# Both token halves interleaved behind the last loop of a decoder layer

## The diff under test

Only the phase behind the last loop is touched. On TensorE the first half's T2 moves ahead of the last O, and the query products of tiles 0 and 1 move ahead of the second half's T2; those of tiles 2 and 3 stay behind the last Q. On VectorE the first half is normed among the second half's additions, at norm 1 and at norm 2; the first half's division moves ahead of the second half's maxima, and the first half's mean square and expert input move ahead of the second half's norm. GpSimd and ScalarE get the order that goes with it: GpSimd takes the factor of the first half's mean square ahead of the second half's norm 2, and ScalarE copies the first half's transposed expert input before it squares the second half.

```diff
--- before.py
+++ after.py
@@ -340,7 +340,6 @@
         head = both("Y") + both("O")
         tail = ([("B", 0, 0), ("C", 0, 0)] + steps[0:2] + tiles_of("N", 0) + steps[2:3] + tiles_of("N", 1) +
                 steps[3:4] + [("G", 0, 0)] + steps[4:] + [("CT", 0, c) for c in halves])
-        rows_in = [job for c in halves for kind in ("T2", "Q") for job in tiles_of(kind, c)]
         attend = [job for c in halves for kind in ("PT", "V") for job in tiles_of(kind, c)]
         first_jobs = both("T") + x_jobs(range(CT)) + z_head + tail
         between_jobs = ([("ZL", 0, 0)] + tiles_of("Y", 0) + [("ZL", 1, 0)] + tiles_of("Y", 1) + both("O") + tiles_of("T2", 0) +
@@ -349,7 +348,7 @@
                         [("N", 0, c) for c in halves] + steps[4:5] + [("G", 0, 0)] + steps[5:] + [("TN", 0, 0), ("C", 0, 0)] +
                         both("TN")[1:] + [("CT", 0, c) for c in halves])
 
-        alone_jobs = head + rows_in + attend + tail
+        alone_jobs = head[:-1] + tiles_of("T2", 0) + head[-1:] + tiles_of("Q", 0) + tiles_of("T2", 1) + tiles_of("Q", 1) + attend + tail
 
         def banks_of(with_c):
 
@@ -835,9 +834,11 @@
                     for c in halves:
                         last_product(b, c)
                 else:
-                    for n in (1, 2, 3):
-                        for c in halves:
-                            norm_scale(n, r, c)
+                    for c in halves:
+                        norm_scale(1, r, c)
+                    for c in halves:
+                        norm_scale(2, r, c)
+                        norm_scale(3, r, c)
 
             def between(ph):
                 r, b, n_row = ph.c_row, ph.a_row, ph.n_row
@@ -1666,25 +1666,31 @@
                     add_to_stream("O", 0)
                     ph.wait_taken(dve, ("O", TH - 1, 0))
                     norm_stats(ph, 1, xt, 0)
-                    add_to_stream("O", 1)
+                    add_tile("O", 4)
+                    add_tile("O", 5)
                     norm_apply(ph, 1, xt, xn_c, xn_c_ready, 0)
+                    add_tile("O", 6)
+                    add_tile("O", 7)
                     ph.wait_taken(dve, ("O", TT - 1, 0))
                     norm_stats(ph, 1, xt, 1)
                     score_max(0)
                     norm_apply(ph, 1, xt, xn_c, xn_c_ready, 1)
+                    divide(0)
                     score_max(1)
-                    divide(0)
                     divide(1)
                     add_to_stream("V", 0)
                     ph.wait_taken(dve, ("V", TH - 1, 0))
                     norm_stats(ph, 2, xt, 0)
-                    add_to_stream("V", 1)
+                    add_tile("V", 4)
                     norm_apply(ph, 2, xt, xc16, x16_ready, 0)
+                    add_tile("V", 5)
+                    add_tile("V", 6)
+                    mean_square(0)
+                    add_tile("V", 7)
                     ph.wait_taken(dve, ("V", TT - 1, 0))
                     norm_stats(ph, 2, xt, 1)
-                    mean_square(0)
+                    expert_input(0)
                     norm_apply(ph, 2, xt, xc16, x16_ready, 1)
-                    expert_input(0)
                     mean_square(1)
                     expert_input(1)
                     route_scores(ph)
@@ -2130,9 +2136,12 @@
                     if job[0] == "Y":
 
                         continue
+                    if job == ("T2", 0, 1):
+                        query_out(ph, 0)
+                        query_out(ph, 1)
                     if job == ("PT", 0, 0):
-                        for a in range(TH):
-                            query_out(ph, a)
+                        query_out(ph, 2)
+                        query_out(ph, 3)
                     if job[0] == "V" and job[1] >= TH:
                         query_out(ph, job[1])
                     do(ph, *job)
```

## The program it belongs to

```python
x = x + attn(layernorm(x), ...)                 # selective scan, gated, y @ W_out
x = x + xattn(layernorm(x), ctx_1024, ...)
x = x + ffn(layernorm(x), ...)
# xattn
q = lin(lin(h, hW, hb), qW, qb); c = lin(ctx, cW, cb); k = lin(c, kW, kb); v = lin(c, vW, vb)
attn = softmax(q @ k.T / 16)
out = lin(attn @ v + q, oW, ob)
# ffn
xc = x.astype(bfloat16)
normed = (xc * rsqrt(mean(xc * xc) + EPS) * norm_weight).astype(bfloat16)
logits = (normed @ gate_weight.T + gate_bias).astype(bfloat16)
scores, idx = top_k(logits, 2); w = softmax(scores)
combined = sum of the two chosen experts' outputs, weighted by w
out = xc + combined
```

## Baseline

| | before |
|---|---|
| time, median of 3 runs | 1512.31 us (1512.23 to 1516.82) |
| the profiled execution's own time | 1520.43 us |
| its span | 1518.3 us |
| VectorE busy | 1332.0 us (88%) |
| TensorE busy | 1224.9 us (81%) |
| ScalarE busy | 999.1 us (66%) |
| GpSimd busy | 950.8 us (63%) |
| from 1349 to 1412 us of the span, TensorE busy | 41.2 of 63 us |
| the same stretch, VectorE busy | 31.6 of 63 us |

### One profiled run, no edit

One profiled execution on the slowest core, in us unless ns is written; L12 is line 12 of the kernel. 1 busy time (PEld: TensorE's weight loads), 2 busy tenths in 40 slices (PEclk: granted clock), 3 DMA queues, 4 the chain that ended last, 5 costly groups with the idle time before them and its releaser, 6 DMA issues. The chain is left out here.

```text
span 1518.3 us, 22645 instructions
## 1 busy us (share of the span) xinstructions
PE 1224.9 (81%) x6134; PEld 857.8 (56%) x6134; DVE 1332.0 (88%) x1744; ACT 999.1 (66%) x1467; POOL 950.8 (63%) x522
## 2 busy tenths in 40 slices
PE   5978887689788888898788878899677777786897
PEld 2446664574455555684455555685355555575465
DVE  5479999888799999999799999999899999974687
ACT  5755555346877877836887877837677767722554
POOL 1379899505689979614698988724698988731000
PEclk9989998699799999999899999999789878887799
DMA  8112230411121212422121322512111112210111
GB/s 259 64 63 59 80 98 28 170 54 58 57 70 58 81 63 79 164 80 72 43 84 55 83 64 69 173 53 71 64 42 60 44 56 69 84 52 28 53 60 55
DMA packets 87884, 114.66 MB, mean 76 GB/s; under 512 B 9708, under 2 KB 62837, under 8 KB 87806
## 3 DMA queue, kind: packets, MB, share of 16 engines
q1 hardware_dynamic: 83708, 110.99, 23.1%
q10 hardware_dynamic: 4098, 2.74, 0.6%
HBM read 88.98 MB, written 24.73 MB: 75 GB/s over the span
## 5 line engine op out<-in xcount | busy, mean ns | idle before, releaser
L1823 DVE TENSOR_TENSOR_SCAN work<-ps,work 128x1024 f32<-128x1024 f32 x192 | 438.7, 2286 | 34.0 <-ACT ps L1295 31.9
L2416 PE MATMUL ps<-ident,work 128*128 128x128 f32 x1536 | 299.7, 317 | 164.9 <-DVE stage L1871 52.8
L1295 ACT ACTIVATE ps<-dt,a_neg 128x1024 f32<-128x1024 f32 x256 | 285.0, 1116 | 125.0 <-DVE work L1823 84.4
L2416 PEld LDWEIGHTS ps<-ident,work 128*128 128x128 f32 x1536 | 191.7, 158 | 289.7 <-DVE stage L1871 113.8
L884 POOL TENSOR_TENSOR work<-dtu,b_bc 128x1024 f32<-128x1024 f32 x124 | 289.7, 2367 | 45.0 <-PE ps L2416 43.9
L1871 DVE SCALAR_TENSOR_TENSOR stage<-ps,c_tok,stage 128x512 f32<-128x512 f32 x360 | 255.5, 736 | 13.1 <-PE ps L2416 11.2
L2438 PE MATMUL ps<-w,work 128*128 (+1 forms) x1024 | 250.6, 390 | 3.0 <-DVE work L2005 1.8
L2438 PEld LDWEIGHTS ps<-w,work 128*128 128x128 f32 x1024 | 195.9, 195 | 41.2 <-issue 3.4
L2388 PE MATMUL ps<-nfT,w 128*128 128x512 bf16 x512 | 164.5, 417 | 27.1 <-DVE work L1941 15.4
L884 POOL TENSOR_TENSOR work<-dtu,w_out 128x1024 f32<-128x1024 f32 x64 | 149.3, 2354 | 42.5 <-PE ps L2416 42.5
L903 POOL TENSOR_TENSOR stage<-stage,work 128x512 f32<-128x512 f32 x120 | 150.2, 1275 | 40.5 <-ACT work L1318 40.5
(11 more groups left out here) (191 smaller groups left out, 1923.4 us busy)
## 6 DMA issues: line engine op xcount, KB each, us to landing
b_bc<-b_rows SPq DMA_DIRECT2D x32, 512.0 KB, 4.7
w_out<-b_rows SPq DMA_DIRECT2D x32, 512.0 KB, 4.6
wbc<-combine_rows SPq DMA_DIRECT2D x64, 256.0 KB, 4.0
work<-z_rows SPq DMA_DIRECT2D x8, 1024.0 KB, 7.3
dtu<-conv_rows SPq DMA_DIRECT2D x12, 512.0 KB, 6.4
conv_rows<-mix SPq DMA_DIRECT2D x20, 256.0 KB, 2.7
stage<-in_x SPq DMA_DIRECT2D x8, 512.0 KB, 6.2
z_rows<-mix SPq DMA_DIRECT2D x16, 256.0 KB, 2.7
```

The costliest lines, as they stand in the source:

```text
L1295: act.activation(decay_in(d, alone, opening), dt[:, d, :], ACT.Exp, scale=a_neg[:, bass.ds(it * 2 + (d * N + hf * (N // 2) + par), 1)]).th ...
L1823: dve.tensor_tensor_scan(h, decays, h, 0.0, ALU.mult, ALU.add).then_inc(scan_done, 1)
L2416: mm = pe.transpose(ps[:, a % HT_BANKS, d * P:(d + 1) * P], slot(par, d)[:, a * P:(a + 1) * P], ident[:, :])
```

## A guess before measuring

The prediction took the 63 us behind the last loop as a chain of hand-overs where only links count, not busy time. Sum: 2.4 + 2.05 + 0.6 - 0.25 = 4.8 us, giving 1507.5 us, range 1504.8 to 1511.2.

## Measured

New time over old: 0.9958, so close to no change.

The changed kernel took 1509.12 us (median of 20 runs, 1504.39 to 1511.78), the kernel before, run beside it, 1514.14 us (20 runs, 1509.17 to 1520.59). The ratio is 0.9958, 95% interval 0.9947 to 0.9969: faster, by 6.4 us of 1514.14 (4.7 to 8.0). The medians alone differ by 5.0 us.

What follows compares the result with a forecast made beforehand.

Steps and rivals of the forecast that it cites:

- First norm: Between the last loop's additions and the second norm: norming the first half early starts the second norm 2.4 us earlier.
- Query products: Behind the last scores: two of four query-product tiles move into the wait for the second norm, 2.05 us more gained.
- TensorE's clock: In the stretch with clock 0.64: fewer gaps on TensorE may raise its clock, allowed 0.6 us.
- Value products: From the first value product to the last value tile: TensorE is full there and nothing moves.
- Second norm: At the last expert input: earlier statistics, but ScalarE's copy precedes the second squares; about 0.25 us later, nothing gained.
- The way to the other side: Ahead of the second half's transposes: moved query products at half clock hold them up, other delays cost too; about 1513 us.

## Afterwards

### Why the prediction was right, and where its sizes were off

The main cause of the measured outcome (ratio 0.9958, 6.4 us): in the phase behind the last loop the way to the first value product became 7.38 us shorter, because the first half is normed earlier and because two query products now fill TensorE's wait for the second norm, which above all keeps its clock up. The phase, from its first addition to the router's last step, became 7.37 us shorter in the trace, 52.87 us instead of 60.24; behind the first value product nothing was won or lost. The 7.38 us have three parts:

- 3.04 us are the earlier first norm and the order that goes with it. They were left when only the two query products were put back.
- 2.79 us are TensorE's clock, which the two query products keep up while they fill the wait for the second norm. They came back when the two products were made in that wait, with a result that is thrown away, and made again behind the scores. The second half's scores took 4.43 us with the wait empty and 2.34 us with it filled.
- 1.55 us are the two products' own time: what came on top when they were made in the wait only.

So the two query products are behind 4.34 us of it, more by the clock than by their own time. These sizes are from one traced execution of each kernel. The timed runs bear out the last two parts together: with the two products put back the median was 1513.18 us (10 runs) against 1509.12.

The forecast was 4.8 us, 1507.5 us, range 1504.8 to 1511.2. The time, 1509.12 us, lies in it, and the direction was right. The gain was larger than the sum: 6.4 us by the ratio, 5.0 us by the medians, 7.37 us in the trace. That the time still came out 1.6 us above the forecast is due to the kernel before, whose median went from 1512.31 us in 3 runs to 1514.14 in 20. Two misses in opposite directions brought the time nearer to the forecast than the sum deserved, and that is luck.

- First norm: forecast 2.4 us from norming the first half early and the second half after the first scores' maxima, with the last output tile 1.1 us later on VectorE. The first half was normed 4.84 us into the phase instead of 8.25, the last output tile came 1.23 us later, and the second norm began 3.03 us earlier (13.04 us against 16.07). The mechanism was right, the size a little low: the scores were finished while VectorE took its statistics, so that the four maxima ran back to back from 1356.11 to 1357.18. A part of the excess is the clock again: the first scores took 2.26 us where they had taken 3.84. From their start to the second norm it was 4.46 us before and 4.10 after; by this estimate from the two traces the clock's part is 0.36 us. No run tested it alone.
- Query products: forecast 2.05 us as half of the 4.09 us that four tiles took before. They brought 1.55 us. The 4.09 us had been measured while the clock was still coming up from half (granted clock 0.50 in the first 0.9 us, 0.97 in the next): the first tile took 1.50 us, a tile at full clock 1.03. At full clock four tiles take 3.62 us and two 1.89, so that 1.73 us were to be won, and 0.17 of these went into a longer wait for ScalarE's copies of the probabilities (0.90 us of idle time ahead of the first value product, 0.73 before).
- TensorE's clock: forecast 0.6 us. This is the step that was mis-sized: filling the wait with work that is thrown away shortened the phase by 2.79 us. Before, the second scores followed gaps of 2.06 and 0.78 us and ran 4.45 us at a granted clock of 0.50, which is the 1.2 GHz level; in the changed kernel, behind gaps of 1.55 and 0.83 us, they ran 2.34 us at 1.00, the 2.4 GHz level. The clock of 0.64 in that stretch had been read, but the 16 score instructions at half speed alone held 2.1 us to be won, and the transposes ahead of them more (1.45 us before, 1.04 after). The Trainium skill, page "TensorE: Matmul & The Clock Gate", section "HAM oscillation — how this bites in real kernels", describes a matmul kernel whose short bursts are each followed by a longer wait for a DMA: TensorE falls back to its lower clock in the wait, and the next burst starts cold. The trace agrees in kind: with the two products put back, a wait of 3.28 us behind scores of 2.26 us was followed by transposes at a granted clock of 0.55 and scores at 0.52. In the kernel before, the clock fell behind shorter waits as well, of 1.81 and 0.83 us with 1.09 us of transposes between them, and all of these were waits for VectorE or ScalarE.
- Value products: forecast unmoved, and so they were: 11.68 us from the first product to the last tile's addition in both kernels.
- Second norm: forecast a loss of 0.25 us, as ScalarE's early copy would hold the second squares back and eat the earlier statistics. Measured, the last expert input came 9.18 us after the last value tile's addition, against 9.16 before: nothing won. With the two products put back, and with them made twice, the same order of ScalarE gave 9.34 us, a loss of 0.18, close to the forecast; there the transposes of the first expert input took 1.03 and 1.04 us, in the changed kernel 0.87. The reason given was right: with ScalarE's old order put back alone, the same stretch took 7.66 us.
- The way to the other side, query products at half clock that hold up the second transposes, was real but did not happen here. With the products moved alone in the old kernel they took 2.81 us for two tiles, and the second transposes started 0.97 us later in the phase; 0.60 of that came from the first scores ahead of them, which took 4.44 us instead of 3.84, and 0.37 was hold-up. The phase still gained 3.21 us. In the changed kernel the early first norm had kept TensorE busy up to the scores, and the products ran in 1.99 us.

### What to carry to other kernels

Where a chain of short hand-overs goes through TensorE, compare the length of one burst with the same burst at full clock before costing a move. Here the clock that fell around a wait was worth 2.79 us and the time of the moved work 1.55 us; work from behind the chain, moved into the wait, won both. When two halves are interleaved, check each in-order engine for an instruction that waits for the first half and stands ahead of what the second half needs: one early copy on ScalarE took back 1.5 us. Short phases in a long kernel are best compared from their own first instruction, since the first instruction of this one stood 4.6 us apart in two executions with the same code ahead of it.

### What the runs showed of the hardware

How short the waits were that went with a lower clock: gaps of 1.81 and 0.83 us on TensorE, with 1.09 us of transposes between them, were followed by scores at a clock of 0.61 in the kernel before and of 0.50 where only the query products were moved, and a gap of 3.28 us by scores at 0.52. Behind gaps of 1.55 and 0.83 us, with the two query products and the transposes between them, the clock was 1.00 in the changed kernel, and the scores took 2.34 us in the two other runs with the same gaps. The times of all these runs go together: second scores took 4.45 and 4.43 us in the two kernels without work in the wait, and 2.34 us in all four with it.

The length of a stretch at the lower clock is not fixed. The same first scores behind the same gaps took 3.84 us in one execution and 4.44 us in another: in the first the granted clock was 0.50 for 3 us and 0.94 in the last one, in the second it was 0.50 throughout. So the time of a burst at the lower clock, read from a single trace, can be off by 0.6 us.
